# Attention's quad loop written out, its diagonal steps and maxima units interleaved, and a new order of pieces

## The edit

The loop over quads goes on every engine: all 16 quads are written out. Inside a chunk, each diagonal step is now followed by qc wide ones, where all wide steps came first and the four diagonal ones last; the accumulator's start and stop go with the first and last step in the new order. The narrow maxima units are interleaved with full ones: those of chunk 3 with its own full units, those of chunks 0, 1 and 2 together with the full units of 1 and 2. ORDER is another string, with as many letters of each kind. The work of each step and unit is as before.

```diff
--- before.py
+++ after.py
@@ -54,7 +54,13 @@
 
 def steps_of_quad():
 
-    return [(qc, kt) for qc in range(NC) for kt in range(4 * qc + 4)]
+    steps = []
+    for qc in range(NC):
+        wide = iter(range(4 * qc))
+        for i in range(4):
+            steps.append((qc, 4 * qc + i))
+            steps += [(qc, next(wide)) for _ in range(qc)]
+    return steps
 
 
 def group_units(g):
@@ -65,6 +71,8 @@
 
 STEPS = steps_of_quad()
 NS = len(STEPS)
+FIRST = {min(s for s in range(NS) if STEPS[s][0] == qc) for qc in range(NC)}
+LAST = {max(s for s in range(NS) if STEPS[s][0] == qc) for qc in range(NC)}
 SB = 3
 NP = 4
 SLOTS_F = 2
@@ -78,14 +86,31 @@
 
 
 
-ORDER = "FSFSFSWSFFSWRSFSWSFFSWSFWWRSFFSWSFFSWSFFSWSFFSWSFFSWSFSOSFSFSWSFFSWWRSFFSWSFOSFSWSFFSWSFFSWSWSMFSWSFFSWSFFSWSOSFSFWSMSFSFWSFWWRSFFSWSFOSFSWSFFSWSFFSWFSWSFFSWSFFSWSFFSWSFFSWSFFSWSFFSWMSFFSWSFFSWSFSWSMS"
+ORDER = "FSWSFFSWRSFFSWSFSFSFSWSFFSWWRSOSFFSWSFFSWSFWSFFSWSFFSSFSWSFFSWSFWFSWRSOFSWSFFSWSFFSWSFFSWSFSFSFSWSFFSWSMOSWSFFSWSFWSFWFSWSFFSWRMSFFSWSFFSWSFFSWSFFSWSFFSWSFFSWSFFSWSFSFSWSFWSFFSWSFMSWSFFSSWSFOSFSWFSWSM"
 PROLOGUE_M_LAG = 2
 MASK_STEPS = 15
 
 
+def interleave(narrow, full):
+
+    out, a, b = [], 0, 0
+    while a < len(narrow) or b < len(full):
+        if b == len(full) or (a < len(narrow) and (2 * a + 1) * len(full) <= (2 * b + 2) * len(narrow)
+                              and a * len(full) <= b * len(narrow)):
+            out.append(narrow[a])
+            a += 1
+        else:
+            out.append(full[b])
+            b += 1
+    return out
+
+
 def quad_fills():
 
-    units = [u for g in MAX_ORDER for u in group_units(g)]
+    narrow, full = {}, {}
+    for g in range(NC):
+        narrow[g], full[g] = group_units(g)[:5], group_units(g)[5:]
+    units = interleave(narrow[3], full[3]) + interleave(narrow[0] + narrow[1] + narrow[2], full[1] + full[2])
     closing = {max(i for i, u in enumerate(units) if u[1] == g) for g in range(NC)}
     opening = {min(i for i, u in enumerate(units) if u[1] == g) for g in range(NC)}
     return [(u, i in closing, i in opening) for i, u in enumerate(units)]
@@ -460,15 +485,10 @@
 
             return q * USES + (P0 - 1 + u)
 
-        def loop_quads(eng, body):
-
-            body(0, 0, LISTS["first"])
-            body(0, 1, LISTS["middle"])
-            with eng.Fori(1, NQ // 2 - 1) as i:
-                body(i, 0, LISTS["middle"])
-                body(i, 1, LISTS["middle"])
-            body(NQ // 2 - 1, 0, LISTS["middle"])
-            body(NQ // 2 - 1, 1, LISTS["last"])
+        def each_quad(body):
+
+            for q in range(NQ):
+                body(q // 2, q % 2, LISTS["first" if q == 0 else "last" if q == NQ - 1 else "middle"])
             body(NQ // 2, 0, LISTS["tail"])
 
         def columns(s):
@@ -529,7 +549,7 @@
                 for g in range(NC - 1):
                     rows(0, g, PROLOGUE.index(("M", g, None)) + 1)
                 sp.wait_ge(zeros_made, 1)
-                loop_quads(sp, body)
+                each_quad(body)
                 sp.wait_ge(y_zeroed, 16 * NQ)
 
             @block.gpsimd
@@ -590,15 +610,8 @@
                         elif tok == "O":
                             add(b - (k == 0) if back else b, (k - 1) % 4 if back else k, number(q, u) + 1, x)
 
-                quad(0, 0, LISTS["first"])
-                for k in range(1, 4):
-                    quad(0, k, LISTS["middle"])
-                with pool.Fori(1, B - 1) as b:
-                    for k in range(4):
-                        quad(b, k, LISTS["middle"])
-                for k in range(3):
-                    quad(B - 1, k, LISTS["middle"])
-                quad(B - 1, 3, LISTS["last"])
+                for q in range(NQ):
+                    quad(q // 4, q % 4, LISTS["first" if q == 0 else "last" if q == NQ - 1 else "middle"])
                 quad(B, 0, LISTS["tail"])
                 pool.wait_ge(added, NQ * NC)
 
@@ -622,7 +635,7 @@
                                                      ACT.Exp, scale=SCALE).then_inc(probs_ready, 1)
                         elif tok == "R":
                             read_out(q - back, x)
-                loop_quads(act, body)
+                each_quad(body)
 
             @block.vector
             def _(dve):
@@ -699,7 +712,7 @@
                     else:
                         m += 1
                         take_max(n, n % SLOTS_F, m, 0, 0, x)
-                loop_quads(dve, body)
+                each_quad(body)
 
             @block.tensor
             def _(pe):
@@ -757,7 +770,7 @@
                 def score(q, pr, par, s, hp):
                     qc, kt = STEPS[s]
                     c0 = columns(s)
-                    if kt == 0 and hp == 0:
+                    if s in FIRST and hp == 0:
                         pe.wait_ge(rows_in[par][qc], (pr + 1) * ROWS_SENT)
                     n = s * QH + 2 * hp
                     at_least(pe, probs_ready, pair_read_before(q, par, n, SB, NS * QH))
@@ -776,11 +789,11 @@
                     pe.wait_ge(probs_ready, (q * NS + s + 1) * QH)
                     if kt >= 4 * qc:
                         pe.wait_ge(masked, (q * NC + qc) * 4 + kt - 4 * qc + 1)
-                    if kt == 0:
+                    if s in FIRST:
                         at_least(pe, outs_ready, q * NC + qc)
                     for h in range(QH):
                         last = mm(acc[VW * h:VW * h + VW, c0:CH], V[:, par, kt, VW * h:VW * h + VW],
-                                  probs[:, s % NP, h, c0:CH], start=(kt == 0), stop=(kt == 4 * qc + 3),
+                                  probs[:, s % NP, h, c0:CH], start=s in FIRST, stop=s in LAST,
                                   skip_group_check=True)
                     last.then_inc(pv_done, 1)
 
@@ -809,7 +822,7 @@
                     else:
                         m += 1
                         turn_max(n, n % SLOTS_F, m, x)
-                loop_quads(pe, body)
+                each_quad(body)
 
 
 def first_floats(X, n):
```

## What the kernel has to compute

```python
def _L0_attn_ref(x, W_qkv, W_out):
    ...
    qkv = jnp.einsum('bsd,ndh->bnsh', x, W_qkv)
    q, k, v = jnp.split(qkv, 3, axis=-1)
    attn = jnp.einsum('bnqh,bnkh->bnqk', q, k) * scale
    mask = -1e10 * (1.0 - jnp.tril(jnp.ones((S, S))))
    attn = softmax(attn + mask, axis=-1)
    out = jnp.einsum('bnqk,bnkh->bnqh', attn, v)
    out = out.reshape(B, -1, S)
    return jnp.einsum('bds,nhd->bsd', out, W_out)

x = x + _L0_attn_ref(_layernorm(x), ...)
x = x + _L0_ffn_ref(_layernorm(x), ...)
```

## The kernel as it stood

| | |
|---|---|
| time, median of 3 runs | 3618.19 us (3612.77 to 3624.33) |
| the profiled execution's own time | 3605.91 us |
| its span | 3604.2 us |
| mean granted TensorE clock | 0.931 |
| TensorE busy | 3202.9 us, 89% |
| VectorE busy | 2186.6 us, 61% |
| ScalarE busy | 1872.5 us, 52% |
| GpSimd busy | 669.9 us, 19% |

### Profiler output for the unedited kernel

One profiled execution on the slowest core, in us unless ns is written; L12 is line 12 of the kernel. 1 busy time (PEld: TensorE's weight loads), 2 busy tenths in 40 slices (PEclk: granted clock), 3 DMA queues, 4 the chain that ended last, 5 costly groups with the idle time before them and its releaser, 6 DMA issues. The chain is left out here.

```text
span 3604.2 us, 69024 instructions
## 1 busy us (share of the span) xinstructions
PE 3202.9 (89%) x24666; PEld 2196.1 (61%) x24666; DVE 2186.6 (61%) x3329; ACT 1872.5 (52%) x3774; POOL 669.9 (19%) x720
## 2 busy tenths in 40 slices
PE   6967999999999999999998469999999999999980
PEld 4533443434344343434442259999999999999980
DVE  5427888888788888888883773333333333333325
ACT  2322877778677777867777253333333333333320
POOL 0020111111111111111111011423232332424210
PEclk9985999999899999989999759999999999999995
DMA  7752111121111111111110510211111111201009
GB/s 246 237 191 79 40 48 52 60 61 60 49 42 46 47 60 61 60 49 42 52 40 13 222 53 24 71 35 60 48 48 48 48 64 32 78 25 46 30 18 373
DMA packets 91541, 266.77 MB, mean 74 GB/s; under 512 B 20160, under 2 KB 22208, under 8 KB 82624
## 3 DMA queue, kind: packets, MB, share of 16 engines
q1 hardware_dynamic: 72960, 210.83, 17.6%
q0 software_dynamic: 15360, 41.96, 3.7%
q10 hardware_dynamic: 2880, 9.44, 0.6%
HBM read 147.86 MB, written 113.25 MB: 72 GB/s over the span
## 5 line engine op out<-in xcount | busy, mean ns | idle before, releaser
L621 ACT ACTIVATE probs<-scores 128x512 f32<-128x512 f32 (+3 forms) x2560 | 1226.8, 531 | 474.1 <-PE scores L766 427.5
L637 DVE TENSOR_REDUCE maxima<-fill 128x2 f32<-128x1024 f32 x768 | 908.9, 1220 | 125.7 <-PE fill L719 119.8
L766 PE MATMUL scores<-Q,K 50*128 50x512 f32 (+3 forms) x2560 | 608.5, 472 | 70.2 <-ACT probs L621 51.2
L766 PEld LDWEIGHTS scores<-Q,K 50*128 50x128 f32 x2560 | 248.7, 191 | 651.3 <-ACT probs L621 610.8
L782 PE MATMUL acc<-probs,V 128*32 128x512 f32 (+3 forms) x5120 | 616.8, 562 | 1.3 <-POOL probs L575 0.9
L1333 DVE TENSOR_TENSOR X<-X,gu 128x512 f32<-128x512 f32 x320 | 220.0, 688 | 549.5 <-ACT X L1295 549.5
L1295 ACT ACTIVATE X<-gu 128x512 f32<-128x512 f32 x320 | 191.4, 598 | 641.5 <-PE gu L1380 641.5
L1380 PE MATMUL gu<-x_hi,w_hi 128*128 128x256 f32 x2560 | 500.3, 277 | 3.9 <-DVE x_lo L1318 2.1
L1380 PE MATMUL gu<-x_lo,w_hi 128*128 128x256 f32 x2560 | 500.0, 277 | 0.0
L1380 PE MATMUL gu<-x_hi,w_lo 128*128 128x256 f32 x2560 | 499.8, 277 | 0.0
L1380 PEld LDWEIGHTS gu<-x_hi,w_hi 128*128 128x128 f32 x2560 | 386.7, 188 | 4.4 <-issue 4.4
(11 more groups left out here) (175 smaller groups left out, 3317.7 us busy)
## 6 DMA issues: line engine op xcount, KB each, us to landing
qparts<-parts SPq DMA_DIRECT2D x128, 128.0 KB, 2.2
kparts<-parts SPq DMA_DIRECT2D x128, 128.0 KB, 2.3
vstore<-vst SPq DMA_DIRECT2D x16, 1024.0 KB, 4.2
Q<-qparts SPq DMA_DIRECT2D x128, 128.0 KB
K<-kparts SPq DMA_DIRECT2D x128, 128.0 KB
V<-vstore SPq DMA_DIRECT2D x16, 1024.0 KB, 16.3
yrows<-zeros SPq DMA_DIRECT2D x16, 1024.0 KB, 4.2
y_again<-yrows SPq DMA_DIRECT2D x16, 1024.0 KB, 27.1
```

The costliest lines, as they stand in the source:

```text
L621: nc.scalar.activation(probs[:, s % NP, h, c0:CH], scores[:, bank(s * QH + h, par, SB, NS * QH), c0:CH], ACT.Exp, scale=SCALE).then_inc(pr ...
L637: last = nc.vector.tensor_reduce(maxima[:, g, :, hp, t4, part], both, AXX, ALU.max)
L766: last = mm(scores[:, bank(n + a, par, SB, NS * QH), c0:CH], K[r0:r0 + KROWS, par, kt // 4, hp, kt % 4 * P:(kt % 4 + 1) * P], Q[r0:r0 + KR ...
```

## Measured

The edit saved 1.4% of the run time.

The changed kernel takes 3568.07 us (median of 4 runs, 3560.86 to 3570.14), against 3616.55 us before in the same comparison: a ratio of 0.986, 95% interval 0.9838 to 0.9882. It is faster by 1.4%, 48 us. Executions over 1.5% above the fastest of the same kernel are left out of every ratio.

The account below looks back on a forecast made before the run. TensorE was taken to bound attention, its pace set by the granted clock. About 1300 us of attention lose 6%, about 80 us including 18 us of stalls: 3618 less 80 is 3538 us, range 3480 to 3605.

Parts of the forecast that it names:

- Attention is bound by TensorE, and its pace hangs on the granted clock: In attention TensorE is busy 186.97 of 200 us; the same loop runs 6 to 8% faster where the clock doesn't fall.
- The jumps cost more than their stall: At the loop's jumps in attention: writing out removes about 18 us of stall and the low clock behind them.
- The other quads reach the undisturbed pace, 80 us: The 1300 or so us of attention outside the undisturbed stretch lose 6%, about 80 us, the 18 us of stalls included.
- the undisturbed stretch: Attention at 1600 to 1800 us before the change: clock 1.00 throughout, 1495 matmuls in 200 us instead of 1403.
- Spreading the narrow units and steps helps the clock too: At a quad's start in attention: full units put among the narrow ones should help the clock; no separate size given.
- The stages ahead and behind stay: Outside attention: the stages before and after it stay as they are, no time won or lost.
- The other side, more waits of scores for probabilities: In attention's quads: 6 us won return as 8 us of waits each, giving about 3650 us; chance of slower 0.15.

## Review

### Why the prediction was right on the direction and half right on the size

The prediction was faster, 3538 us in a range of 3480 to 3605; the kernel went from 3616.55 to 3568.07 us, a ratio of 0.986 (0.9838 to 0.9882). The main cause of the gain is that the loop is written out, so that its jumps are gone: with the writing out alone, every order left as before, the kernel took 3556.44 us, a ratio of 0.9841 (0.9798 to 0.9884), the whole gain. The new order of steps, units and pieces adds nothing to that which the times can show. The two gains overlap, though: with the new order alone, inside the old loop, the kernel took 3589.74 us, 28 us less than before, and from there writing out brings 22 us more. A quad below is one of attention's 16 equal parts, and a maxima unit a piece of it in which TensorE makes scores and VectorE takes their maxima.

- **Attention is bound by TensorE, and its pace hangs on the granted clock: right.** A quad took 98.2 us at a clock of 1.00 and up to 108.6 us where the clock fell or the loop turned back.
- **The jumps cost more than their stall: right.** Before, TensorE stood still for up to 3.9 us at each of five jumps, 18.2 us in all, and the low clock came behind. With the writing out alone the fourteen quads between the first and the last went from 1452.0 to 1384.1 us, 68 us less. Of this 18 us are the stalls. About 12 us, an estimate from one pair of quads, are the difference of 1.0 us between the last quad in the loop (99.27 us, no jump in it, clock 1.00) and the first one behind it (98.23 us, clock 1.00), times twelve quads of the loop. The other 38 us are left for the clock and what it drags along: in these fourteen quads TensorE spent 147 us at 1.2 GHz before and 20 us with the writing out alone. Before, 82 us of low clock lay across the five jumps; the prediction put all falls at the start or the turn of a pass, but some came 28 to 57 us into a quad. The loop was written out on all engines at once, and no run shows what TensorE's alone is worth. The Trainium skill, "Runtime: NRT & Kernel Launch", section "Instruction fetch mechanics", says that a taken branch to a target that isn't held breaks the sequential prefetch, and that execution waits for the fetch; this case's trace agrees with a wait at that place, 3.93 us for nothing but issue, and no run here shows what was fetched.
- **The other quads reach the undisturbed pace, 80 us: the step that failed, in size.** The sum took it that no fall of the clock would be left. Its own figures are rough: the ratios are 6.6 and 8.6%, not 6 to 8%, and attention outside the undisturbed stretch is about 1450 us, not 1300, of which 6% is nearly 90 us. The full change's undisturbed quads are in fact quicker than assumed, 96.8 to 97.3 us. But only seven of sixteen quads ran at a clock of 1.00, and the mean clock of the run hardly moved, 0.931 to 0.932: of low clock attention had 163 us before and has 160 us now. Over the whole of attention the clock gave nothing back; the 42 us won there are, as far as these rows tell, the stalls and the quicker pace. The falls moved from behind the jumps to two new places. One is a stretch 25 to 27 us into a quad, where seven of fifteen quads had a fall; over the fourteen middle quads the time lost against 96.9 us each is 33 us. The other is the last quad, which went from 99.2 to 117.5 us.
- **Spreading the narrow units and steps helps the clock too: wrong.** With the writing out alone, quads 2 to 15 ran at 0.98 to 1.00 and took 1384.1 us; with the new order on top they ran at 0.92 to 1.00 and took 1390.0 us; their low clock was 20 us and 79 us. Its quicker pace, 96.9 instead of 98.2 us, is eaten by the falls. Inside the old loop the same order did help, 3589.74 us, a ratio of 0.9923, but not by the clock, which was low for 166 us of attention against 163 us before; so its worth depends on what surrounds it. The pieces of the order belong together: written out, spread steps with the old units and ORDER were slower than the kernel before (ratio 1.0101), the old steps with the new units and ORDER took 100.7 us a quad.
- **The stages ahead and behind stay: right, to within 4 us.** Attention's first score matmul started at 329.8 us before and 328.4 us after; from its last weigh matmul to the end it was 1621.7 us before and 1626.0 us after.
- **The other side, more waits of scores for probabilities: didn't come.** Over the whole of attention they held the weight loads up for 610.8 us before and 587.7 us after, and the matmuls for 51.2 and 58.9 us.

The loss in the last quad is shown by an experiment: it has no next quad whose maxima fill TensorE's gaps, and its clock was low. When it was made to compute those 39 maxima units all the same, for nobody, its clock was 1.00 instead of 0.75, it took 97.6 instead of 117.5 us, and the kernel 3544.91 us, a ratio of 0.9803 (0.9762 to 0.9843). The missing work isn't enough by itself: the kernel before lacks it in its last quad as well and still held a clock of 0.98 there, writing out alone 0.92, the new order inside the old loop 0.90. Written out, the last quad stood at 0.75 with the whole new order, at 0.78 with the spread steps under the old units and ORDER, and at 0.71 with the old steps under the new units and ORDER. So either half of the new order goes with a low clock there; why is open, and each figure is of one profile. The falls 25 to 27 us into a quad are less settled. When two narrow score steps ahead of that place were widened, three of fifteen quads had one instead of seven, and attention was 15 us shorter in that profile; but five of the fourteen quads between the first and the last still had a fall somewhere, and the interval of the ratio (0.9821, 0.979 to 0.9852) overlaps that of the full change. Why writing out with the new order leaves those falls at all, while with the old order the falls behind a quad's start (6.5 us into every second one) last only 3.4 us, stays open.

### What to carry to other kernels

In this kernel each of the five jumps of the loop cost TensorE a stall of up to 3.9 us and up to 20.5 us of low clock around it; where the instruction stream allows, try the loop written out, and time that alone before an order is changed with it. When the gain of removed disturbances is added up from an undisturbed stretch, count the falls of the clock as something that can come back elsewhere, and look at the last pass by itself: here the work that filled TensorE's gaps was missing there. A row by quad, with its clock, shows at once which of the two, pace or clock, a change has moved.

### What the runs showed of the hardware

Added work made the kernel faster: 156 more matmuls and 48 more VectorE operations in the last quad took it from 117.5 to 97.6 us, because TensorE stayed at 2.4 GHz instead of spending half the quad at 1.2 (a mean clock of 0.75 is half the time at each level). The Trainium skill, "TensorE: Matmul & The Clock Gate", section "What's actually happening", puts it that the throttled state is the default and activity releases it; this pair of runs agrees, with 1.00 against 0.75. The last quad of the kernel before, at 0.98 without the added work, shows that the missing work alone doesn't make the clock fall.

In the last quad of the full change the clock fell without any long standstill: in the list of TensorE's work from 1858 to 1911 us the longest gap is 0.78 us. In the full change seven of fifteen quads had a fall 25 to 27 us after their start. Here are the 8 us from 20 to 28 us after the start of a quad that kept its clock, with TensorE busy for 7.25 us, and the last 51 us of the last quad, busy for 44 and yet at 1.2 GHz throughout.

```profile
1150.89:1158.89 8.00, 7.25 (x52) 3.01 (x48) 7.63 (x8) 5.82 (x15) 1.27 (x2) 1.00 0.51 162
...
1888.12:1939.60 51.48, 44.23 (x178) 11.49 (x178) 0.87 (x3) 27.18 (x55) 2.76 (x4) 0.50 0.00 0
```
